# Lower halves of the convolution's tap weights on GpSimd in place of VectorE

## The edit

The function that subtracts the high half of the combined taps from their f32 values now issues its instructions on GpSimd, with the same operands, tiles and semaphores. Its calls move to GpSimd's queue: those for leaves 0 and 1 after the first memset of pads, those for leaf `p + 2` at the head of the step of leaf `p`, before the memsets and additions of that step. VectorE keeps the f32 sums of taps, with the condition for them written anew to the same steps.

```diff
-        def dve_tap_rest(dve, p):
-
-            dve.wait_ge(tap_high, p + 1)
+        def pool_tap_rest(pool, p):
+
+            pool.wait_ge(tap_high, p + 1)
             wh, wl = weights(p)
             for t, n, view in tap_sources(p):
                 h, o = (w[:, t:t + n, :, :].rearrange("p t k d -> p t (k d)") for w in (wh, wl))
-                last = nc.vector.tensor_tensor(o, view, h, ALU.subtract)
+                last = nc.gpsimd.tensor_tensor(o, view, h, ALU.subtract)
             last.then_inc(tap_rest, 1)
...
             pool_pads(pool, 0, slice(0, G))
+            pool_tap_rest(pool, 0)
+            pool_tap_rest(pool, 1)
             for leaf in range(NALL):
                 g, p = divmod(leaf, NLEAF)
+                if leaf + 2 < NLEAF:
+                    pool_tap_rest(pool, leaf + 2)
                 if g == 0 and p in (8, 16):
...
             dve_tap_sum(dve, 0)
-            dve_tap_rest(dve, 0)
-            dve_tap_rest(dve, 1)
             for leaf in range(1, 4):
                 differences(dve, leaf)
...
-                    if p + 2 < NLEAF:
-                        if (p + 3) % 3 == 0 and p + 3 < NLEAF:
-                            dve_tap_sum(dve, p + 3)
-                        dve_tap_rest(dve, p + 2)
+                    if p % 3 == 0 and p + 3 < NLEAF:
+                        dve_tap_sum(dve, p + 3)
```

## The program it belongs to

```python
h = jnp.maximum(_layernorm(x, axis=-1), 0.0)
xc = jnp.transpose(h, (0, 2, 1))
y = jax.nn.relu(_bn(_conv1d(xc, conv1_w, 0), ...))
y = _bn(_conv1d(y, conv2_w, 8), ...)          # conv2_w is 256 x 256 x 17
x_conv = jnp.transpose(jax.nn.relu(y + xc), (0, 2, 1))
...                                            # distances, messages
gi = concatenate([x_conv, x_nmp]) @ w_ih.T + b_ih
gh = h @ w_hh.T + b_hh
...                                            # gates
out = x + (1.0 - z) * nn_ + z * h
```

## Where the time went without the edit

| | |
|---|---|
| median of three executions | 1991.97 us (1991.87 to 1993.01) |
| profiled execution: its own time, its span | 1995.82 us, 1993.9 us |
| TensorE matmul, busy | 1911.8 us (96%) |
| VectorE, busy | 1621.8 us (81%) |
| ScalarE, busy | 1018.0 us (51%) |
| GpSimd, busy | 327.9 us (16%), 241 instructions |
| granted TensorE clock, mean | 0.986 |

### One profiled run, no edit

The page is one execution under the profiler, slowest core; times in us unless marked ns, Lnnn a source line. Parts: engine busy times, 40 slices in busy tenths (PEclk is TensorE's granted clock), DMA queues, the critical chain, the costliest instruction groups (busy, mean ns, idle before and its releaser), DMA issues.

```text
span 1993.9 us, 27756 instructions
## 1 busy us (share of the span) xinstructions
PE 1911.8 (96%) x9114; PEld 937.4 (47%) x9114; DVE 1621.8 (81%) x2270; ACT 1018.0 (51%) x1458; POOL 327.9 (16%) x241
## 2 busy tenths in 40 slices
PE   4898889999999999998999999999999999999997
PEld 4543344444444444444454545454545454545453
DVE  7689997889688868976888888888888888888885
ACT  4825474446444531345555555555555555555553
POOL 1000110011001100111222221212222222121212
PEclk9999999999999999998999999999999999999999
DMA  6213335433544355327363636353535354444441
GB/s 218 87 74 132 108 110 185 174 127 118 203 138 133 117 189 154 104 80 185 67 124 64 125 63 123 66 116 74 112 78 111 78 107 82 103 86 99 90 85 21
DMA packets 264940, 224.87 MB, mean 113 GB/s; under 512 B 142549, under 2 KB 225386, under 8 KB 264618
## 3 DMA queue, kind: packets, MB, share of 16 engines
q1 hardware_dynamic: 247210, 190.19, 38.7%
q10 hardware_dynamic: 17024, 33.56, 4.6%
q0 software_dynamic: 640, 0.28, 0.1%
HBM read 157.39 MB, written 66.59 MB: 112 GB/s over the span
## 4 chain that ended last, share of the span: by engine, by line
PE 54%; DVE 0%; ACT 0%; POOL 0%; POOLq 0%; issue 0%; DVEq 0%; ACTq 0%
PE pg L1749 37%; PE px L1792 9%; PE pu L1769 4%; PE pu L1759 2%; PE pu L1782 1%; POOL al L1422 0%; DVE mg L1645 0%; POOLq L1259 0%; ACT L1505 0%; ACT ah L1510 0%; DVE mg L1642 0%; ACT lin_right L1492 0%; ACT sf L1489 0%; ACT sf L1488 0%; DVE nn L1586 0%
## 5 line engine op out<-in xcount | busy, mean ns | idle before, releaser
L507 PE MATMUL kp<-chs,wring 128*128 128x512 f16 x1984 | 618.8, 389 | 17.7 <-issue 7.1
L507 PE MATMUL kp<-cls,wring 128*128 128x512 f16 x992 | 385.3, 388 | 0.0
L507 PEld LDWEIGHTS kp<-chs,wring 128*128 128x128 f16 x1984 | 191.7, 97 | 272.6 <-issue 27.3
L1422 POOL TENSOR_TENSOR al<-ex,ah 128x512 f16<-128x512 f32 x128 | 163.7, 1279 | 609.3 <-ACT ah L1510 609.3
L1749 PE MATMUL pg<-ch,y_room 128*128 128x512 f16 x768 | 260.1, 380 | 0.0
L1749 PE MATMUL pg<-nh,y_room 128*128 128x512 f16 x768 | 260.0, 379 | 0.0
L421 ACT ACTIVATE chs<-work_room 128x1048 f16<-128x1048 f32 (+1 forms) x104 | 112.0, 1077 | 238.4 <-PE kp L507 171.1
L1657 DVE SCALAR_TENSOR_TENSOR ex<-ex,mask_t 128x512 f32<-128x512 f32 x128 | 138.2, 1079 | 49.3 <-ACT ex L1505 45.2
L427 DVE TENSOR_TENSOR cls<-work_room,chs 128x1048 f16<-128x1048 f32 (+1 forms) x104 | 144.9, 1394 | 32.9 <-ACT chs L421 32.9
L1510 ACT ACTIVATE ah<-ex 128x512 f16<-128x512 f32 x128 | 80.6, 630 | 174.8 <-DVE ex L1657 171.1
L507 PEld LDWEIGHTS kp<-cls,wring 128*128 128x128 f16 x992 | 96.0, 97 | 123.8 <-issue 3.5
(11 more groups left out here) (269 smaller groups left out, 3358.4 us busy)
## 6 DMA issues: line engine op xcount, KB each, us to landing
wring<-tap_scratch SPq DMA_DIRECT2D x57, 512.0 KB, 3.6
wring<-tap_scratch SPq DMA_DIRECT2D x24, 768.0 KB, 4.4
conv_scratch<-y_room ACTq DMA_DIRECT2D x8, 2048.0 KB, 10.5
spare<-h_scratch SPq DMA_DIRECT2D x32, 512.0 KB, 5.5
spare<-in_adj SPq DMA_DIRECT2D x64, 256.0 KB, 6.6
out_t<-in_x SPq DMA_DIRECT2D x128, 128.0 KB, 3.0
xc_t<-conv_scratch SPq DMA_DIRECT2D x32, 512.0 KB, 9.1
adj_t<-in_adj SPq DMA_DIRECT2D x64, 256.0 KB, 7.1
```

What stands on the lines that cost most here:

```text
L507: last = nc.tensor.matmul(kp[(2 * leaf + ob) % KRING][:, :, :], w[:, t, k, ob * P:(ob + 1) * P], x[:, :, k, t:t + E], start=(i == 0), stop ...
L1422: nc.gpsimd.tensor_tensor(al[m % 2][:, :], ex[m % 2][:, :], ah[m % 2][:, :], ALU.subtract)\
```

## A guess before measuring

VectorE's full queue was taken to set TensorE's pace in the convolution's first group. 1992 + 3 (VectorE's net loss) + 1 (start of products), less up to 1 us of queue order, gave 1995 us, range 1986 to 2004.

## Measured

New time over old: 1.0025, so close to no change.

The kernel with the subtractions on GpSimd takes 1997.64 us (median; 1995.68 to 1998.27), the kernel before, on the same chip, 1992.44 us. The ratio is 1.0025, 95% interval 1.0017 to 1.0034: slower by 5.2 us, inside the range that was forecast and on the side that was held likeliest (slower by over 0.2%), which the interval reaches by a narrow margin only.

A forecast was written before the change was run, and what follows sets the result against it.

The forecast's parts named there:

- What bounds the kernel there: First convolution group, 200 to 300 us: VectorE's load sets the pace; TensorE waits 9.0 us for low halves of batches.
- The price of GpSimd's work beside VectorE: On two-SBUF-operand instructions VectorE loses about two thirds of each GpSimd microsecond: perhaps 1.2 to 1.8 us a leaf.
- The net on VectorE: After 1.14 us saved, VectorE gains nothing or loses up to 0.6 us a leaf: about 3 us over twelve leaves.
- The start: At the start of the products a late GpSimd subtraction can stretch the differences TensorE waits for by about 1 us.
- The other side: GpSimd falls mostly beside VectorE's PSUM reads or waits; VectorE keeps most of 14 us: about 1983 us (over 0.2% faster: 0.2).

## Looking back

### Why the time went up, and what the prediction had right

**The main cause.** GpSimd's subtraction and a VectorE instruction with two operands in SBUF, the on-chip memory, exclude each other, and each holds the other out until it ends (an instruction of VectorE that met a GpSimd subtraction at its start took 3.2 us and not 1.25, and ended 1.1 us after it). The move took subtractions off VectorE that were 35.9 us of its busy time, and VectorE's other instructions grew by 34.3 us, which shows as busy time. With memsets on GpSimd that write the same places and read nothing, in place of the subtractions, so that VectorE is relieved and not blocked, the kernel took 1971.5 us: the relief is worth 20.2 us. Putting the reads back costs 26.1 us (1997.6 us). With VectorE's subtractions kept and GpSimd repeating them, the kernel took 2014.9 us, so the GpSimd instructions by themselves cost 23.2 us, 4.0 us of them a wait for the repeat. The change is the small difference of two large effects, the relief and the holding (26.1 less 20.2 is 5.9 and not 5.2, because the kernel before had a median of 1991.8 us beside these experiments and of 1992.4 beside the change).

**What bounds the kernel there: right.** The forecast was that TensorE waits for VectorE's full queue in the first group of the convolution. TensorE's waits from 110 to 335 us and the times move together: 3.6 us of waits and 1971.5 us with the memsets, 11.2 and 1983.4 with the subtraction cut into pieces of 256 columns, 18.3 and 1992.4 before, 21.4 and 1997.6 after, about 34 and 2014.9 with VectorE's subtractions repeated on GpSimd. The times move somewhat more than the waits. Two things in the rows lie that way: the granted clock (1.00 from 200 to 300 us with the memsets, 0.96 before, 0.93 with the repeat) and, with the repeat, a first product held up by 10.2 us instead of 7.1.

**The price of GpSimd's work beside VectorE: right in size, wrong in form.** The forecast took VectorE to lose two thirds of each shared microsecond, 1.2 to 1.8 us a leaf. It lost 34.3 us over the 27 leaves (the smaller products of the first group), 1.3 us a leaf. But it does not lose a part: it loses all that is left of GpSimd's instruction when it comes to one with two SBUF operands, and nothing in the additions from PSUM or in the layer norm's statistics. A fifth of the loss, 6.9 us, is in one small instruction with a single SBUF operand (128x4 elements, 0.17 us alone, up to 2.00 here), which the forecast did not count. The GpSimd subtraction itself is 2.12 us for two taps when nothing stands in its way, not 2.5.

**The net on VectorE: the size about right, the place in part luck.** A loss of 0 to 0.6 us a leaf was forecast, 3 us over the twelve leaves between 200 and 300 us, and nothing net later on. TensorE's waits grew by 3.1 us in all, but only 1.4 us of that lies from 200 to 312 us (12.5 before, 13.9 after); the other 1.6 us came from 150 to 200 us, a stretch for which the forecast had no loss. Over the whole kernel VectorE's busy time did not grow but fell by 1.6 us. Why it is a loss all the same is argued and not tested: the first four of the moved instructions, 3.8 us, stood before the last of the first batches was ready, where VectorE waits anyway (1.4 us before, 7.8 after), so that saving bought nothing, and behind that point VectorE had some 2 us more to do than before.

**The start: too large.** About 1 us was put down for it. TensorE's wait before the first product grew by 0.3 us, from 7.1 to 7.4; the product itself began 0.8 us later (102.0 and 102.8), the other part of which had come up before that wait.

**The other side: the right way, sized too small.** If VectorE kept what it saved, 1983 us was forecast. That case, made with the memsets, is 1971.5 us. The term counted the twelve leaves from 200 to 300 us and the 9 us of waits there for a batch's low half; the relief also took the waits of 5.5 us around 160 us down to 2.0, and brought clock back.

**Ruled out:** the place of the work in GpSimd's queue. With the two pairs of additions moved ahead of the subtractions the kernel took 1997.3 us.

**Left open:** how the 5.2 us divide. In the two profiled executions the kernel after is 4.4 us behind where the second group's products begin (326.5 us before, 330.9 after, so the first group runs to about 326 us and not to 310). Of these, 0.6 us come up ahead of the first product's wait, 0.3 in it, 3.1 in the waits of the group, and the remaining 0.4 goes with the lower granted clock (0.93 against 0.97 from 150 to 200 us). Where the 0.6 us come from is open. Behind the group the execution of the kernel before has a wait of 1.6 us, at 797 us, that the other has not, which is most of why the two differ by 2.0 us only at the end (1995.8 against 1997.8, the one of before being 3.4 us over its median).

### What to carry to other kernels

Before work is moved between VectorE and GpSimd, list the operands: what reads SBUF on GpSimd stands in the way of each VectorE instruction with two SBUF operands (and here of one small instruction with a single one), and its whole length is at stake, not a share. A saving of 1.22 us bought with 2.12 us of holding is no saving when VectorE's queue is full. What worked here was work that only writes, or short GpSimd instructions: the same subtraction cut into pieces of 256 columns turned 5.2 us lost into 8.3 us won.

### What the runs showed of the hardware that was not expected

- The holding is total, and it is hidden: a product of 128x4 elements took 2.10 us in place of 0.16 and is listed as busy. VectorE's share of busy time was 81% before and after, though 35 instructions of 38.4 us had gone.
- GpSimd's subtraction of f16 from f32 took 2.12 us for 1024 columns, 1.15 for 512, and about 0.67 for 256 when not held up, so four pieces in a row cost 2.55 us against 2.12 for the whole; a memset of 1024 f16 columns took 0.95 us and held up no VectorE instruction on two SBUF operands in the first group.
- One VectorE instruction with one SBUF operand is caught as well: `ve<-mv` (L299, 128x4, 0.17 us alone) took up to 2.00 us in the kernel after, 6.9 us in all. Unlike those with two operands it is held up by writes too: up to 0.82 us beside the memsets, ending with the memset (160.89 and 160.87 us). The Trainium skill, "SBUF — State Buffer", section "Who interferes with whom", counts `tensor_scalar` among the operations that can enter a fast mode on both ports and then contend with GpSimd. The 0.82 us beside a memset agree with that; no run here separates that mode.
